# A two-layer transformer on eight cores: reciprocals stored without a turn, context products with the context as the stationary side, and the second layer in two chunks of rows

## The edit

1. VectorE's reciprocals go to HBM as they stand, one number per partition and column, each a transfer of 4 bytes; TensorE's transpose and ScalarE's copy are gone, except in units 15 and 31, where TensorE turns a tile already widened to 64 columns per head and ScalarE copies it to `r_sb`.
2. Products with the context: the context (keys, values) is the stationary side with 32 columns in a quarter of the array, and weights or queries stream 128 or 256 columns. The outcomes are then turned by TensorE and copied once more (`ktr`, `ktt`, `vtr`, `vtt`, `kwr`, `kwt`, `cst`, `ct`). The zero-padded `k_diag` tiles are gone. Layer 1's cross query weight and context come in turned from the host.
3. Layer 1's own rows are worked in two chunks of 128: 16 units, with 128 queries each, and a cross-attention, norms and feed-forward for each chunk. Queries are still projected 256 at once. VectorE copies no transposed probabilities any more.
4. The Newton steps of the root have two operations for each tile in place of three for all; two low parts of weights go to GpSimd; cross and hidden products start at the high part of their input.
5. All places in `STARTS` are new; 43 `warm` steps in place of 35.

```diff
-CHUNKS_OF = (N // W, OWN // W)
+TILES_OF = (GT, 1)
+CHUNKS_OF = (N // W, OWN // P)
 UNITS = PAIRS * sum(CHUNKS_OF)
-OUT_PARTS = ((0, 6), (6, 8))
+OUT_PARTS = ((0, 7), (7, 8))
 SCALE = float(DH) ** -0.5
 EPS = 1e-5
-CHAIN = 12
...
+LOW_POOL = (1, 4)
...
+def spread_before(u, parity=None):
+
+    return sum(v not in SPREAD_BY_PE and parity in (None, v % 2) for v in range(u))
...
+def tiles(li, n=1):
+
+    return range(GT if n == 0 else TILES_OF[li])
+
+
+def rows_of(li, n, c):
+
+    k = len(tiles(li, n))
+    return slice(c * k, c * k + k)
+
+
+def width(li):
+
+    return TILES_OF[li] * P
+
+
+def turned_parts(u):
+
+    return range(1 if layer(u) else KT // 2)
+
+
+def asked_by(u):
+
+    return u - PAIRS if layer(u) and chunk(u) else u
 
 
 SWAP = [i ^ 1 for i in range(32)]
...
-def root_newton(dve, half_var, sq, y, step, n):
-
-    dve.wait_ge(step, n)
-    dve.tensor_tensor(sq, y, y, ALU.mult).then_inc(step, 1)
-    dve.wait_ge(step, n + 1)
-    dve.tensor_tensor(sq, sq, half_var, ALU.mult).then_inc(step, 1)
-    dve.wait_ge(step, n + 2)
-    dve.scalar_tensor_tensor(out=y, in0=sq, scalar=1.5, in1=y, op0=ALU.add, op1=ALU.mult).then_inc(step, 1)
-
...
+def root_newton(dve, half_var, sq, y, step, before, n):
+
+    k = y.shape[1]
+    for t in range(k):
+        col = slice(t, t + 1)
+        dve.wait_ge(step, before[t])
+        dve.tensor_scalar(sq[:, col], y[:, col], y[:, col], half_var[:, col], ALU.mult, ALU.mult).then_inc(step, 1)
+    for t in range(k):
+        col = slice(t, t + 1)
+        dve.wait_ge(step, n + t + 1)
+        dve.tensor_scalar(y[:, col], sq[:, col], 1.5, y[:, col], ALU.add, ALU.mult).then_inc(step, 1)
...
             def spill_recips(u):
-                sp.wait_ge(S["r_made"], at("r_made", "rc", u))
-                if u >= 2:
-                    sp.wait_ge(r_in[u % 2], 16 * 2 * (u // 2))
-                sp.dma_start(r_s[u % 2, :, :].rearrange("h (t q) -> h t q", q=P), r_row[:, :]).then_inc(r_spilled, 16)
+                sp.wait_ge(S["recip_made"], at("recip_made", "recip", u))
+                if spread_before(u, u % 2):
+                    sp.wait_ge(r_in[u % 2], 16 * 2 * spread_before(u, u % 2))
+                k = TILES_OF[layer(u)]
+                sp.dma_start(r_s[u % 2, :, 0:k * P].rearrange("h (t q) -> q h t", q=P),
+                             recips[:, u % 2, 0:2 * k].rearrange("q (h t) -> q h t", t=k),
+                             allow_slow_non_contiguous=True).then_inc(r_spilled[u % 2], 16)
 
             def spread_recips(u):
-                sp.wait_ge(r_spilled, 16 * (u + 1))
+                sp.wait_ge(r_spilled[u % 2], 16 * (spread_before(u, u % 2) + 1))
                 if u >= 2:
                     sp.wait_ge(S["o_made"], at("o_made", "o", u - 2))
                 for head in range(2):
-                    sp.dma_start(r_sb[half(head), u % 2, :], r_s[u % 2, head:head + 1, :].broadcast_to([DH, W])
+                    cs = slice(0, width(layer(u)))
...
+            def weight_low(c):
+                hi, lo = weight(c)
+                pool.wait_ge(S["w_hi_made"], at("w_hi_made", "whi", c))
+                pool.tensor_tensor(lo, source(c), hi.bitcast(F32), ALU.subtract).then_inc(S["w_lo_pool"], 1)
...
-            def three(out, a_hi, a_lo, b_hi, b_lo):
+            def three(out, a_hi, a_lo, b_hi, b_lo, rows=None, turned=False):
 
                 pe.matmul(out, a_hi, b_hi, start=True, stop=False)
-                pe.matmul(out, a_lo, b_hi, start=False, stop=False)
+                if turned:
+                    pe.matmul(out, a_hi, b_lo, start=False, stop=False)
+                else:
+                    pe.matmul(out, a_lo, b_hi, start=False, stop=False)
+                if rows:
+                    pe.wait_ge(S["h_lo_made"], at("h_lo_made", "low", *rows))
+                if turned:
+                    return pe.matmul(out, a_lo, b_hi, start=False, stop=True)
                 return pe.matmul(out, a_hi, b_lo, start=False, stop=True)
 
             def keep_warm(k):
...
             def from_context(kind, li):
 
                 claim(kind, li)
                 pe.wait_ge(kv_in, 16 * 2 * (li + 1))
-                pe.wait_ge(S["ctxT_made"], at("ctxT_made", "ctxc", li))
+                if li:
+                    pe.wait_ge(ctxT_in, 16)
+                else:
+                    pe.wait_ge(S["ctxT_made"], at("ctxT_made", "ctxc", li))
                 w = (ck if kind == "kt" else cv)[li]
-                for j in range(PAIRS):
-                    ins = pe.matmul(pj(kind, li)[:, j * J:(j + 1) * J], w[0:CD, j * P:(j + 1) * P], ctxT[:, :],
+                for a in range(P // J):
+                    ins = pe.matmul(pj(kind, li)[quadrant(a), 0:W], ctxT[:, li, :], w[0:CD, a * W:(a + 1) * W],
                                     start=True, stop=True)
                 ins.then_inc(S["pj_full"], 1)
 
-            def turn_query_weight(i):
-                claim("wqt", i)
-                pe.wait_ge(cqw_in, 16)
-                for j in range(4):
-                    ins = pe.transpose(pj("wqt", i)[:, j * P:(j + 1) * P], wq_raw[:, 4 * i + j, :], ident[:, :])
+            def turn_from_context(kind, li):
+                claim(kind, li)
+                if kind == "ktt":
+                    pe.wait_ge(S["k_rows_kept"], at("k_rows_kept", "ktr", li))
+                else:
+                    pe.wait_ge(S["v_rows_kept"], at("v_rows_kept", "vtr", li))
+                rows = rows_from_context(li, kind == "vtt")
+                for b in range(2):
+                    ins = pe.transpose(pj(kind, li)[:, b * P:(b + 1) * P], rows[:, b * P:(b + 1) * P], ident[:, :])
                 ins.then_inc(S["pj_full"], 1)
...
             def fold_keys(e):
 
                 claim("kw", e)
+                pe.wait_ge(cqw_in, 16)
                 pe.wait_ge(S["kT_made"], at("kT_made", "ktc"))
+                for p in range(PAIRS):
+                    i = p // (P // J)
+                    ins = pe.matmul(pj("kw", e)[quadrant(p % (P // J)), i * D:(i + 1) * D], kT[half(e), p, :],
+                                    wqT[half(e), p, :], start=True, stop=True)
+                ins.then_inc(S["pj_full"], 1)
+
+            def turn_folded_keys(e):
+                claim("kwt", e)
+                pe.wait_ge(S["kw_rows_kept"], at("kw_rows_kept", "kwr", e))
                 for i in range(2):
-                    pe.wait_ge(S["wqT_made"], at("wqT_made", "wqc", i))
-                for p in range(PAIRS):
-                    ins = pe.matmul(pj("kw", e)[:, p * J:(p + 1) * J], wqT[half(e), p, :], kT[half(e), p, :],
-                                    start=True, stop=True)
+                    ins = pe.transpose(pj("kwt", e)[:, i * P:(i + 1) * P], cq_sin[:, 2 + e, i * P:(i + 1) * P], ident[:, :])
                 ins.then_inc(S["pj_full"], 1)
...
-                out, ts = scores("sm", u, t), slice(t * P, t * P + P)
+                place = u % 2 * GT + t if li == 0 else 2 + p if chunk(u) else p % 2
+                out = scores("sm", u, t)
                 for n, (q, k) in enumerate(((q_hi, k_hi), (q_lo, k_hi), (q_hi, k_lo))):
                     for head in range(2):
-                        ins = pe.matmul(out[:, head, :], q[half(head), u % 2, ts], k[half(head), p, :],
+                        ins = pe.matmul(out[:, head, :], q[half(head), place, :], k[half(head), p, :],
                                         start=(n == 0), stop=(n == 2))
                 ins.then_inc(S["s_full"], 1)
...
                 claim("t", u, head, kk)
-                pe.wait_ge(S["exp_made"], last("exp_made", [("exp", u, t, head) for t in range(GT)]))
-                for k in range(2):
-                    for t in range(GT):
-                        kt, at_col = 2 * kk + k, k * W + t * P
+                pe.wait_ge(S["exp_made"], last("exp_made", [("exp", u, t, head) for t in tiles(layer(u))]))
+                keys_in = KT // len(turned_parts(u))
+                for k in range(keys_in):
+                    for t in tiles(layer(u)):
+                        kt, at_col = keys_in * kk + k, k * width(layer(u)) + t * P
                         ins = pe.transpose(pj("t", u, head, kk)[:, at_col:at_col + P],
                                            probs[:, u % 2, t, head, kt * P:(kt + 1) * P], ident[:, :])
                 ins.then_inc(S["pj_full"], 1)
 
             def recip_rows(u):
                 claim("r", u)
-                pe.wait_ge(S["recip_made"], at("recip_made", "recip", u))
-                pe.transpose(pj("r", u)[0:2 * GT, 0:P], recips[:, :], ident[:, :]).then_inc(S["pj_full"], 1)
+                pe.wait_ge(S["r_wide_made"], at("r_wide_made", "recip", u))
+                for t in tiles(layer(u)):
+                    ins = pe.transpose(pj("r", u)[:, t * P:(t + 1) * P], r_wide[:, t, :], ident[:, :])
+                ins.then_inc(S["pj_full"], 1)
...
                 claim("av", u)
                 for kt in range(KT):
                     for head in range(2):
```

(156 more changed lines are left out.)

505 lines of the change are left out of this document (260 added, 245 removed), and 58 rows, old and new, of the table STARTS.

## What the kernel has to compute

```python
# layer 0 (query and key with rotary positions) and layer 1 (without) have this form;
# cond gives each norm's scale and shift
h = adaln(x, cond)                     # layer norm, then (1 + g) * . + b
q, k, v = h @ wq, h @ wk, h @ wv       # 16 heads of 64, MID = 1024
x = softmax(q @ k.T / 8) @ v @ wo + bo + x            # self-attention, 512 x 512 per head
h = adaln(x, cond)
kc, vc = ctx @ ck, ctx @ cv            # 32 rows of context, 96 wide; layer 0 norms ctx first
x = softmax((h @ cq) @ kc.T / 8) @ vc @ co + bc + x   # cross-attention, 512 x 32 per head
h = adaln(x, cond)
x = gelu(h @ w1 + b1) @ w2 + b2 + x                   # layer 0
x = (a * gelu(gate)) @ w2 + b2 + x                    # layer 1: a, gate = split(h @ w1 + b1)
```

## Baseline

| | |
|---|---|
| time, median of 3 | 324.94 us (321.0 to 352.88) |
| profiled execution | 319.78 us, span of its slowest core 318.0 us |
| spans of the eight cores | 312.0 to 318.0 us |
| busy: TensorE / VectorE / ScalarE / GpSimd | 285.8 / 202.4 / 185.8 / 84.0 us |
| 60 to 80 us (self-attention, layer 0): TensorE / ScalarE | 19.7 / 18.4 of 20 us |
| 240 to 260 us (self-attention, layer 1): TensorE / ScalarE | 20.0 / 16.0 of 20 us |
| 300 to 310 us (end of layer 1): TensorE / VectorE, granted clock | 6.9 / 4.6 of 10 us, 0.84 |
| chain that ended last: TensorE / VectorE / waiting for nothing seen | 70% / 17% / 5% |

### Its profile

One profiled execution on the slowest core, in us unless ns is written; L12 is line 12 of the kernel. 1 busy time (PEld: TensorE's weight loads), 2 busy tenths in 40 slices (PEclk: granted clock), 3 DMA queues, 4 the chain that ended last, 5 costly groups with the idle time before them and its releaser, 6 DMA issues.

```text
span 318.0 us, 6215 instructions; the slowest of 8 cores (312.0 to 318.0 us)
## 1 busy us (share of the span) xinstructions
PE 285.8 (90%) x2068; PEld 222.9 (70%) x2068; DVE 202.4 (64%) x526; ACT 185.8 (58%) x452; POOL 84.0 (26%) x99
## 2 busy tenths in 40 slices
PE   8586899999989999999999968998989999995566
PEld 8564697666668577656788958987666766875456
DVE  2799735967774759674267998447657566345552
ACT  1325346998887798789511333428798968610322
POOL 2067644986982322520023101000000000000000
PEclk9989559999999999999999997979999999999789
DMA  6991111111012100010020035000000001100000
GB/s 145 315 269 44 34 40 45 33 53 34 20 45 58 50 18 21 29 55 19 27 77 2 0 73 161 2 23 10 2 8 28 17 20 29 22 19 0 2 0 16
DMA packets 10238, 14.81 MB, mean 47 GB/s; under 512 B 1632, under 2 KB 6368, under 8 KB 10208
## 3 DMA queue, kind: packets, MB, share of 16 engines
q1 hardware_dynamic: 9344, 13.10, 14.4%
q10 hardware_dynamic: 864, 1.32, 1.8%
HBM read 14.24 MB, written 0.18 MB: 45 GB/s over the span
## 4 chain that ended last, share of the span: by engine, by line
PE 70%; DVE 17%; issue 5%; POOL 3%; ACT 3%; DMA 1%; DVEq 0%; SPq 0%; ACTq 0%; POOLq 0%
PE pj_bank L964 12%; PE s_pair L954 12%; PE pj_bank L987 12%; PE pj_bank L814 5%; PE pj_bank L822 4%; PE pj_bank L999 4%; PE pj_bank L815 3%; PE pj_bank L816 3%; PE pj_bank L850 3%; PE pj_bank L1056 2%; PE s_pair L1025 2%; PE s_pair L1026 2%; PE pj_bank L880 1%; ACT probs L1223 1%; PE pj_bank L830 1%
## 5 line engine op out<-in xcount | busy, mean ns | idle before, releaser
L1223 ACT ACTIVATE probs<-s_pair,negmax 128x512 f32<-128x512 f32 x96 | 65.7, 688 | 12.0 <-DVE negmax L1446 10.9
L1446 DVE TENSOR_REDUCE negmax<-s_pair 128x2 f32<-128x1024 f32 x48 | 58.5, 1220 | 21.9 <-PE s_pair L954 21.6
L1233 ACT COPY pT<-pj_bank 128x512 f32<-128x512 f32 x88 | 48.9, 587 | 11.0 <-PE pj_bank L964 10.5
L964 PE MATMUL pj_bank<-ident,probs 128*128 128x128 f32 x384 | 52.9, 278 | 1.6 <-ACT probs L1223 1.4
L964 PEld LDWEIGHTS pj_bank<-ident,probs 128*128 128x128 f32 x384 | 42.3, 141 | 11.6 <-issue 7.7
L987 PE MATMUL pj_bank<-pT,v_sb 128*64 128x256 f32 x384 | 46.5, 385 | 0.0
L987 PEld LDWEIGHTS pj_bank<-pT,v_sb 128*64 128x64 f32 x384 | 25.5, 136 | 16.4 <-issue 4.1
L760 POOL TENSOR_TENSOR x_own<-x_own,bias_rows 128x256 f32<-128x256 f32 x2 | 1.4, 724 | 97.3 <-DVE h_f L1411 97.3
L954 PE MATMUL s_pair<-k_hi,q_hi 64*128 64x512 f32 x96 | 24.5, 506 | 0.1
L822 PE MATMUL pj_bank<-ident 128*128 128x128 f32 x140 | 23.2, 331 | 1.5 <-POOL ident L743 1.5
L1473 DVE TENSOR_TENSOR oT<-pj_bank,r_sb 128x256 f32<-128x256 f32 x24 | 10.2, 423 | 21.5 <-PE pj_bank L987 15.3
(11 more groups left out here) (188 smaller groups left out, 605.7 us busy)
## 6 DMA issues: line engine op xcount, KB each, us to landing
r_sb<-r_s SPq DMA_DIRECT2D x48, 64.0 KB, 2.6
stage<-w SPq DMA_DIRECT2D x11, 256.0 KB, 2.7
raw<-w ACTq DMA_DIRECT2D x5, 256.0 KB, 11.4
raw<-w SPq DMA_DIRECT2D x3, 384.0 KB, 11.8
wo<-wo SPq DMA_DIRECT2D x2, 512.0 KB, 8.7
rope_cs<-tables SPq DMA_DIRECT2D x1, 544.0 KB, 11.6
raw<-w SPq DMA_DIRECT2D x2, 256.0 KB, 10.2
raw<-w SPq DMA_DIRECT2D x1, 512.0 KB, 13.9
```

Of the source, the lines that this page charges most:

```text
L964: ins = pe.transpose(pj("t", u, head, kk)[:, at_col:at_col + P], probs[:, u % 2, t, head, kt * P:(kt + 1) * P], ident[:, :])
L1223: act.activation(probs[:, u % 2, t, head, :], scores("sm", u, t)[:, head, :], ACT.Exp, bias=negmax[:, u % 2, t, head:head + 1], accum_out= ...
L1233: act.copy(pT[:, u % 2, head, 2 * kk:2 * kk + 2, :], pj("t", u, head, kk).rearrange("p (k q) -> p k q", q=W)).then_inc(S["pt_act"], 1)
L1446: dve.tensor_reduce(negmax[:, u % 2, t, :], scores("sm", u, t)[:, :, :], AX_X, ALU.max, negate=True).then_inc(S["max_made"], 1)
```

## Timing with the edit

Slower: a run takes 113.4% more time than it did.

The changed kernel takes 689.9 us (685.44 to 695.2, 4 runs), the kernel before 334.1 us (321.0 to 352.88, 4 runs). The ratio is 2.134, 95% interval 2.086 to 2.183; it leaves out the runs that fell in a slower state of the chip, 343.26 and 352.88 us before and 692.41 us changed. The profiled execution has spans of 669.6 to 683.5 us on the eight cores.

A forecast was written before the change was run, and what follows sets the result against it. TensorE was taken to bound the kernel, busy 285.8 of 318.0 us. Savings of 8 (middle), 8 (end), 2 (reciprocals) and 1 us (roots, start), less 2 us lost, sum to 17 us from 321.0: 304 us, range 296 to 313.

The forecast's parts named there:

- the 4-byte stores take some 3 us longer to land: Reciprocal stores, 512 a unit in layer 0 and 256 in layer 1, land some 3 us later than the old one.
- its strongest way to end on the other side: Late stores keep banks held at each division, about 1.5 us a unit in layer 1, more in layer 0; near 330 us.
- with the roots, -1: Start of the kernel and shorter roots: together 1 us saved.
- -2 for the reciprocals of both layers: Attention: the small transposes of the reciprocals and their ScalarE copies go, 2 us saved.
- middle, to the first scores of layer 1: Between self-attentions: cross scores save 4 us, context projections 3, key folds and query weight 3; 8 of these 10 counted.
- end of layer 1: After the last output products: 34 us falls to about 26 by overlapping chunks and half-sized steps, 8 us saved.
- Halved products with the values: Layer 1 attention: each half of a 1.9 us unit costs a little more than half, together 2 us lost.

## Afterwards

### Why the prediction was wrong

**The main cause.** Each unit's reciprocals were written to HBM as 512 or 256 separate pieces of 4 bytes, side by side, and such a store took about 19 us to land in place of 1.2 us, counted from its issue to that of the spread, the transfer that reads it back over the partitions. SyncE issues a store and its spread in turn, and the division, which frees the PSUM bank, waits for the spread; so the landing became the pace of the kernel. In layer 0 the spreads of the first and the fifteenth unit are issued at 58.52 and 358.74 us, 21.4 us a unit. From its first scores to its last output product that layer's self-attention took 345.3 us where it took 128.9 us before; in layer 1, where two stores are mostly in flight at once, first scores to last division took 222.2 us in place of 58.1 us. With the old store and its turn put back and all else as changed the kernel took 317.35 us; with this store alone put into the kernel before it took 590.11 us.

**What makes the landing long is crowding, not the count or size of the pieces by themselves.** 512 pieces and 256 pieces landed in nearly the same time, 19.7 and 18.7 us on the profiled core (18.1 to 19.7 and 14.2 to 18.7 us over the eight), and in both sixteen pieces share 64 bytes. With rows of 16 bytes (four to 64 bytes) it was 3.6 us, with rows of 8 bytes (eight to 64) 7.1 us, both with 128 pieces. With the same 4-byte packets placed 64 bytes apart and another array read, the store landed in 2.0 to 3.3 us and the kernel took 304.64 us; side by side, with the same reads, 9.7 to 12.0 us and 514.57 us. That the writes to one small piece of memory wait for each other is the reading of these numbers; no trace shows the memory itself. What remains from 514.57 to 689.9 us comes with reading the crowded array back, by a mechanism that stays open. A store with its numbers apart and read back, which is what a kernel could use, was not run.

The Trainium skill, DMA: Bandwidth & Descriptors, section Specifications, says that below 512 bytes a transfer is done as a read, a change and a write. No run here shows the read and the change themselves. By size alone every 4-byte packet here falls under that rule, at either distance, and what decides is the distance: apart they land in 2.0 to 3.3 us, crowded, with the same reads, in 9.7 to 12.0 us. The same page of the Trainium skill, section Anatomy of one DMA — SWDGE (gpsimd) path, puts most of the roughly 2 us of fixed cost of a DMA on GpSimd's path in the receipt from the target memory. The stores here are issued by SyncE and no trace shows a receipt; what the trace shows is that from 103 to 111 us the DMA engines are busy for a share of 0.03 and less, while a crowded store issued at 99.17 us is not followed by its spread until 116.52 us.

**The step that failed: that the 4-byte stores take some 3 us longer to land.** The prediction named this very path, a late landing that keeps banks held at each division, as its strongest way to end on the other side, with 330 us; the sum that gave 304 us put it at nothing, and slower by over 2% had a chance of 0.04. The path was right and the term was mis-sized: the excess was 18.5 us (19.7 less 1.2), six times as much. Even with 3 us the figure of 330 us did not follow: 1.5 us a unit for 15 units of layer 1 and more than that for 15 of layer 0 come to over 45 us, so to 349 us and above. No row of the kernel before has a store with small neighbouring pieces; the estimate had no measured ground and should have had a wide range and a real chance, above all as the store stood ahead of every division of 30 units.

**The idle time also slows TensorE.** Between units TensorE idles for 10 us and more, and the granted clock falls to 0.50. Its mean over the span is 0.713 on the profiled core, against 0.946 before. A transpose of the probabilities takes 343 ns in the mean, against 278 ns with the numbers apart, and TensorE's busy time is 320.1 us against 275.4 us. TensorE is on only 8% of the chain that ended last, so most of these 45 us lie in time that is waited for anyway; no run separates the part that does not.

**The sum of the rest, judged where the store lands quickly.** The forecast was 304 us. With the numbers 512 bytes apart and another array read in their place the kernel took 305.94 us (span 304.2 us, before 318.0 us), so the sum was nearly met, but not by its terms. The stretches of the two profiled executions differ by 13.8 us in all, where 17 us were forecast:

| stretch, us on the profiled core | before | numbers apart | difference | forecast |
|---|---|---|---|---|
| to the first scores | 34.22 | 30.17 | -4.1 | with the roots, -1 |
| layer 0 self-attention, to its last output product | 128.9 | 123.0 | -5.9 | -2 for the reciprocals of both layers |
| middle, to the first scores of layer 1 | 61.8 | 60.1 | -1.7 | -8 |
| layer 1 self-attention, to the last division's start | 58.1 | 61.6 | +3.5 | +2 |
| end of layer 1 | 35.0 | 29.4 | -5.6 | -8 |

That the total came close is in part luck: 6.3 us too much was forecast for the middle, and the first two stretches gave 7.0 us more than was forecast for them. Each column is one execution; with the numbers 64 bytes apart the first scores came at 28.76 us and not 30.17, so a difference of 1 to 2 us says little.

In the middle TensorE's own work did fall, by more than was counted on. The cross-score products took 7.7 us in place of 15.7, their transposes 2.1 us, and TensorE's busy time there without products that have no use (`warm`) is 45.5 us against 56.0, in part because the new order lets some of the work run before the stretch begins. But the stretch shrank by 1.7 us only, and 7.7 us of `warm` products now stand in it, where there were none. So what missed is the step from less work of TensorE to a shorter stretch. VectorE is busy for 46.2 us of it in both kernels; what holds it was not tried. The end kept 29.4 us where about 26 were forecast; the first chunk's norm (from 258.64 us) and cross-attention scores do run before the last division at 274.80 us, as forecast, but its second norm, from 279.34 us, and its feed-forward still follow it, with the whole row of steps of the second chunk. Halved products with the values cost little: 16 records of a half-sized unit take 1.09 us where a whole unit's took 1.95 us, and all of them take 48.0 us against 46.5 us, 1.5 us more where 2 us were forecast.

**What the old path costs.** I had put the turn of the reciprocals and its copy at 2 us. With it put back the kernel took 317.35 us (313.86 to 320.88), with the numbers apart 305.94 us in a single run: 11 us between them, and at least 8. I placed those steps in the order by hand, and the two kernels also read other arrays, so how much of the 11 us belongs to the steps and how much to their places is open.

### What to carry to other kernels

Before data goes to HBM in another layout, look at how many separate pieces fall into the same 64 bytes, not only at how many there are: sixteen neighbours that are also read back took 19 us, sixteen with another array read 10 to 12 us, one 2 to 3 us. If no row of the profile has such a transfer, time it alone or in the old kernel first, and ask how many units wait for it in turn: 30 small stores, 1.5 KB each in the mean, cost 384 us by being side by side and read back (689.9 against 305.9 us), twenty times the 19 us by which the kernel with numbers apart and another array read is faster than the one before (324.8 us). When one DMA's landing stands between a product and the freeing of its bank, its latency is the pace of every engine.

### What the runs showed of the hardware that was not expected

- A store of 256 numbers side by side takes nearly as long as one of 512 (18.7 and 19.7 us; over the eight cores 14.2 to 18.7 and 18.1 to 19.7 us); with 128 pieces a store of 1 KB takes twice as long as one of 2 KB (7.1 and 3.6 us), as its pieces are more crowded.
- While a crowded store, issued at 99.17 us, is outstanding until 116.52 us, the DMA engines are recorded as idle (share 0.03 from 103 to 107 us, then 0.00). Their busy share does not show it; only the wait of the next issue does.
- Reading the crowded array back makes its next store slower: 19.7 us against 12.4 us in layer 0. The spread of 64 KB itself takes longer too: the median on the cores that show it is 4.6 to 8.9 us in the changed kernel and 2.5 to 2.6 us in the one before. With the same crowded stores and another array read it was 2.8 to 3.0 us on five cores, as with the numbers apart, and 6.5 us on the slowest.
